# A gated recurrence with a routed low-rank expert layer: building the second chunk's tiles behind each product's sums

### What is the reference?

```python
xn = layernorm(x)                       # over features, eps 1e-5
r  = sigmoid(xn @ Wa.T + ba)            # 2048 x 2048 weights
i  = sigmoid(xn @ Wx.T + bx)
a  = exp(-8 * softplus(-Lam) * r)
u  = sqrt(1 - a**2) * (i * xn)
h_t = a_t * h_(t-1) + u_t               # a scan over the positions
# experts: rank 64, 8 of them, one is taken per position
probs = softmax(xn @ Wr.T + br);  e = argmax(probs);  g = max(probs)
ffn   = ((xn @ A[e].T) @ B[e].T) / 64 * g
out   = x + h + ffn
```

### Which lines change?

The plan gets a third list of steps, `late`, which runs after a product's `post` and not between `prep` and `post`. The builds, the later sums of the last 14 statistics tiles, the diagonals and most landings move to it. The first 18 of the 32 statistics tiles are read into `ch` buffers and summed during the experts' products of chunk 0 (items 7 to 13). The sets start 13 products earlier and come every 7 products in the first half and every 6 in the second; their stores stand one product later in the plan, relative to the build. The landings are issued by ScalarE's queue instead of GpSimd's, whose step of the same code is removed. The reloads are reordered, and chunk 1's first four products all come after chunk 0's last, both P1 first.

```diff
--- before.py
+++ after.py
@@ -80,12 +80,11 @@
             out += [] if last else [(c, u + 1, "P1")]
             out += [(c, u, "H3")] if y else []
             out.append((c, u, "P3"))
-            out += [(1, -2, "P1")] if last and c == 0 else []
             out.append((c, u, "P4"))
             if not last:
                 out.append((c, u + 1, "P2"))
             elif c == 0:
-                out += [(1, -2, "P2"), (1, -1, "P1"), (1, -1, "P2")]
+                out += [(1, e, n) for n in ("P1", "P2") for e in EU]
     return out
 
 
@@ -117,13 +116,15 @@
 
 
 ROLE = roles()
+ROWS_E = 18
 GATED = [(0, 0), (0, 1), (1, 0), (1, 1), (0, 2), (0, 3), (1, 2), (1, 3)]
 SPLITS = ((0, (0, 4)), (3, (6,)), (0, (5, 3)), (2, (2, 1)))
 
 
 def extras():
 
-    before, after = {}, {}
+
+    before, after, late = {}, {}, {}
 
     def put(where, q, *step):
         where.setdefault(q, []).append(step)
@@ -139,40 +140,45 @@
             put(before, q + n, "gated", c, n)
         for hp in range(8):
             put(after, AT[c, 2 * hp, "P2"], "bt load", c, hp)
+    for n in range(ROWS_E):
+        put(before, 7 + n // 3, "later load", n)
+        put(after, 8 + n // 3, "later sum", n)
     q = AT[0, 1, "P1"]
-    for n in range(32):
-        put(before, q + n * 3 // 4 - 1, "later load", n)
-        put(after, q + n * 3 // 4 + 1, "later sum", n)
-    put(after, q + 25, "roots")
-    for hh, q in ((0, q + 26), (1, q + 77)):
-        put(after, q, "diagonals", hh)
+    for n in range(ROWS_E, 32):
+        m = (n - ROWS_E) * 3 // 4
+        put(before, q + m - 1, "later load", n)
+        put(late, q + m + 1, "later sum", n)
+    put(late, q + 12, "roots")
+    for hh, q, period in ((0, q + 13, 7), (1, q + 71, 6)):
+        put(late, q, "diagonals", hh)
         put(before, q + 2, "spread", hh, 0)
         put(before, q + 3, "spread", hh, 1)
-        put(before, q + 4, "land", 8 * hh)
+        put(late, q + 3, "land", 8 * hh)
         for kt in range(8):
-            r, s = q + 6 + 6 * kt, 8 * hh + kt
+            r, s = q + 5 + period * kt, 8 * hh + kt
             for k in range(4):
-                put(after, r + k, "build", s, k)
-            put(before, r + 2, "keep", s, 0)
-            put(before, r + 2, "keep", s, 1)
-            put(before, r + 4, "keep", s, 2)
-            put(before, r + 4, "keep", s, 3)
+                put(late, r + k, "build", s, k)
+            put(before, r + 3, "keep", s, 0)
+            put(before, r + 3, "keep", s, 1)
+            put(before, r + 5, "keep", s, 2)
+            put(before, r + 5, "keep", s, 3)
             if kt < 7:
-                put(after, r + 3, "land", s + 1)
+                put(late, r + 4, "land", s + 1)
     last = UNITS - 1
-    for name, parts in (("P1", ((0, 0),)), ("P2", ((4, 0),)), ("P6", ((1, 0), (1, 1))),
-                        ("P5", ((5, 0),)), ("H1", ((0, 1), (5, 1))), ("P7", ((2, 0), (2, 1))),
-                        ("H2", ((4, 1),)), ("P3", ((6, 0), (6, 1))), ("P4", ((3, 0), (3, 1)))):
+    for name, parts in (("P1", ((0, 0),)), ("P2", ((4, 0),)), ("P6", ((1, 0),)),
+                        ("P5", ((5, 0),)), ("H1", ((0, 1), (1, 1))), ("P7", ((2, 0),)),
+                        ("H2", ((4, 1), (5, 1))), ("H3", ((2, 1),)),
+                        ("P3", ((6, 0), (6, 1))), ("P4", ((3, 0), (3, 1)))):
         for j, h in parts:
             put(after, AT[0, last, name] + 1, "reload", j, h)
-    return before, after
+    return before, after, late
 
 
 def plan():
 
     steps = []
     add = steps.append
-    before, after = extras()
+    before, after, late = extras()
 
     def item(q):
         add(("fetch", q + LA))
@@ -182,6 +188,7 @@
         add(("prep", q + LA))
         steps.extend(after.get(q, ()))
         add(("post", q))
+        steps.extend(late.get(q, ()))
 
     add(("constants",))
     for tb in range(2):
@@ -334,7 +341,7 @@
     wb_in = [sem(f"wb_in{j}") for j in range(8)]
     x_in = [[sem(f"x_in{tb}_{n}") for n in range(16)] for tb in range(2)]
     rt_in = [sem(f"rt_in{j}") for j in range(4)]
-    st_in = [sem(f"st_in{j}") for j in range(5)]
+    st_in = [sem(f"st_in{j}") for j in range(6)]
     land_in = [sem(f"land_in{j}") for j in range(2)]
     pair_out = [[sem(f"pair_out{j}_{n}") for n in range(2)] for j in range(2)]
     slot_in = [[sem(f"slot_in{j}_{h}") for h in range(2)] for j in range(7)]
@@ -420,6 +427,10 @@
     all_tiles = bass.AP(pa, 512, [[2816, 128], [512, 2], [256, 2], [1, 256]])
     all_means = bass.AP(pa, 0, [[2816, 128], [256, 2], [0, 2], [1, 256]])
     all_scales = bass.AP(bank[SCB], 0, [[512, 128], [256, 2], [0, 2], [1, 256]])
+
+    def later_tile(n):
+
+        return (ch[n % 6][:], n % 6) if n < ROWS_E else (T[(n - ROWS_E) % 5], (n - ROWS_E) % 5)
 
     def split_source(m):
         first, slots = SPLITS[m]
@@ -814,6 +825,8 @@
                 dst, v, last = {"P1": (S1B, u - 1, "P7"), "P6": (S2B, u - 1, "P3"),
                                 "P7": (S1B, u, "P2")}[name]
                 dst = dst[:]
+                if u == 0 and c == 0:
+                    q.wait_ge(dve_s["later", ROWS_E - 1])
                 if v >= 0:
                     q.wait_ge(dve_r["add", c, v, last])
                 elif c:
@@ -956,15 +969,34 @@
                         act_x.up("spread", hh), 1)
             elif k == "later load":
                 n = a[0]
-                if n >= 5:
+                m = n - ROWS_E
+                t, j = later_tile(n)
+                if n < 6:
+                    q.wait_ge(*split_of(0, 1, n))
+                elif m < 0:
+                    q.wait_ge(dve_s["later", n - 6])
+                elif m >= 5:
                     q.wait_ge(dve_s["later", n - 5])
-                elif n < 4:
-                    q.wait_ge(act_g["hi", 0, n], pool_g["lo", 0, n])
+                elif m < 4:
+                    q.wait_ge(act_g["hi", 0, m], pool_g["lo", 0, m])
                 else:
                     q.wait_ge(pe_made["X3", 7])
                 row = 1024 + n // 4 * 128
-                scalar.dma_start(T[n % 5], xin[row:row + 128, n % 4 * 512:n % 4 * 512 + 512]
-                               ).then_inc(st_in[n % 5].up("later", n, by=16), 16)
+                scalar.dma_start(t, xin[row:row + 128, n % 4 * 512:n % 4 * 512 + 512]
+                                 ).then_inc(st_in[j].up("later", n, by=16), 16)
+            elif k == "land":
+                s = a[0]
+                hh, kt = s // 8, s % 8
+                if kt == 0:
+                    q.wait_ge(pe_spread[hh, 1])
+                else:
+                    q.wait_ge(*[done["pair", s - 1, m] for m in (2, 3)
+                                for done in (act_x, pool_x)])
+                for tb in range(2):
+                    col = 1024 + tb * 512 + hh * 256
+                    src = xT[:, col:col + 256].rearrange("(h k p) n -> k p h n", h=2, k=8)
+                    scalar.dma_start(tiles(2 * tb, 1), src[kt]).then_inc(
+                        land_in[tb].up("land", s, by=16), 16)
...
```

More of the change, by code:

```diff
@@ L1285, in vector_program @@
                 n = a[0]
-                q.wait_ge(st_in[n % 5]["later", n])
-                stats(n // 4, n % 4, T[n % 5], "later", n)
+                t, j = later_tile(n)
+                q.wait_ge(st_in[j]["later", n])
+                stats(n // 4, n % 4, t, "later", n)
             elif k == "diagonals":
@@ L1404, in pool_program @@
                          "pair", s, m)
[L1405 to L1417, removed]
             elif k == "gated":
```

### What did one profiled run look like?

The page is one execution under the profiler, slowest core; times in us unless marked ns, Lnnn a source line. Parts: engine busy times, 40 slices in busy tenths (PEclk is TensorE's granted clock), DMA queues, the critical chain, the costliest instruction groups (busy, mean ns, idle before and its releaser), DMA issues.

```text
span 1686.2 us, 22898 instructions; the slowest of 8 cores (1672.2 to 1686.2 us)
## 1 busy us (share of the span) xinstructions
PE 1601.1 (95%) x7360; PEld 727.8 (43%) x7360; DVE 1010.4 (60%) x1027; ACT 698.7 (41%) x960; POOL 811.2 (48%) x446
## 2 busy tenths in 40 slices
PE   7879999999889899999988999999999999999997
PEld 3334544444334344444433445444444444444443
DVE  1783547676776958686847243646464646555555
ACT  3544343545234353535342223534344444444442
POOL 1694444445555647666644325343444444443431
PEclk9989999999999999999999999999999999999998
DMA  9101247846465554546459703323333333333331
GB/s 265 40 26 51 81 121 186 195 118 144 122 147 144 158 148 124 159 130 183 117 163 321 218 4 116 119 100 113 100 113 100 113 104 111 111 116 102 121 112 51
DMA packets 103446, 213.56 MB, mean 127 GB/s; under 512 B 10528, under 2 KB 43680, under 8 KB 101536
## 3 DMA queue, kind: packets, MB, share of 16 engines
q1 hardware_dynamic: 81584, 157.38, 31.4%
q10 hardware_dynamic: 19184, 46.32, 9.6%
q0 software_dynamic: 2560, 8.39, 2.6%
HBM read 176.40 MB, written 35.65 MB: 126 GB/s over the span
## 4 chain that ended last, share of the span: by engine, by line
PE 70%; DVE 9%; DMA 7%; issue 6%; POOL 3%; ACT 3%; ACTq 0%; DVEq 0%; SPq 0%; POOLq 0%
PE pb L715 58%; PE pb L664 7%; DMA pa<-xT 2%; POOL pa L1381 2%; PE pb L734 2%; PE pb L727 2%; DMA xs<-xd 1%; DMA xd<-pa 1%; POOL ring L1381 1%; DVE pa L1210 1%; DMA wf<-wu 1%; ACT pa L888 1%; DVE pa L1213 1%; DMA ring<-hgd 1%; ACT ring L1024 1%
## 5 line engine op out<-in xcount | busy, mean ns | idle before, releaser
L715 PE MATMUL pb<-xs,ring 128*128 128x512 f16 x6048 | 1338.0, 382 | 49.4 <-POOL ring L1381 23.6
L715 PEld LDWEIGHTS pb<-xs,ring 128*128 128x128 bf16 x6048 | 593.7, 98 | 776.7 <-issue 82.9
L1381 POOL TENSOR_TENSOR ring<-wf,ring 128x1024 bf16<-128x1024 f32 x244 | 561.6, 2307 | 702.8 <-ACT ring L1024 697.6
L1024 ACT ACTIVATE ring<-wf 128x1024 bf16<-128x1024 f32 x244 | 254.5, 1047 | 218.1 <-DVE wf L1190 77.7
L1054 DVE TENSOR_TENSOR ch<-ch,pb 128x512 f32<-128x512 f32 x96 | 65.7, 684 | 274.0 <-PE pb L715 206.3
L664 PE MATMUL pb<-ring,btb 128*128 128x512 bf16 x768 | 177.4, 381 | 0.6 <-DMA ring<-hgd 0.6
L821 ACT ACTIVATE ch<-pb 128x512 f32<-128x512 f32 x104 | 61.5, 591 | 251.3 <-PE pb L715 251.1
L664 PEld LDWEIGHTS pb<-ring,btb 128*128 128x128 bf16 x768 | 75.5, 98 | 92.0 <-issue 2.7
L1078 DVE TENSOR_TENSOR ch<-ch 128x512 f32<-128x512 f32 x64 | 68.1, 1064 | 50.3 <-ACT ch L848 44.5
L1381 POOL TENSOR_TENSOR pa<-pa 128x512 f16<-128x512 f32 x64 | 86.1, 1364 | 25.0 <-ACT pa L888 25.0
L1157 DVE TENSOR_TENSOR wf<-wf 128x1024 f32<-128x1024 f32 x34 | 62.4, 1834 | 38.4 <-POOL ring L1381 29.0
(11 more groups left out here) (116 smaller groups left out, 996.2 us busy)
## 6 DMA issues: line engine op xcount, KB each, us to landing
wf<-wu SPq DMA_DIRECT2D x142, 512.0 KB, 4.9
ring<-hgd ACTq DMA_DIRECT2D x64, 512.0 KB, 4.4
out<-ch SPq DMA_DIRECT2D x64, 256.0 KB, 3.2
ch<-xT SPq DMA_DIRECT2D x62, 256.0 KB, 6.6
xd<-pa SPq DMA_DIRECT2D x112, 128.0 KB, 3.3
xs<-xd SPq DMA_DIRECT2D x14, 1024.0 KB, 16.5
aux<-btu SPq DMA_DIRECT2D x32, 256.0 KB, 5.5
pa<-x ACTq DMA_DIRECT2D x32, 256.0 KB, 5.9
```

The costliest lines, as they stand in the source:

```text
L715: mm = tensor.matmul(bank[b][:], w[:, ks(kt)], xc(j, kt, lo_x), start=(start and kt == 0 and n == 0), stop=(stop and kt == 7 and n == 2), ...
L1024: scalar.activation(hilo(i)[0], wb[ROLE[c, u][SOURCE[name]]], AF.Copy).then_inc(act_w.up("hi", i), 1)
L1381: pool.tensor_tensor(dst, src, hi, ALU.subtract).then_inc(mark.up(*key_of), 1)
```

### How long did it take before?

| | |
|---|---|
| median of 3 runs | 1685.95 us |
| profiled execution, slowest core | 1687.75 us, span 1686.2 us |
| spans of the 8 cores | 1672.2 to 1686.2 us |
| TensorE matmuls busy | 1601.1 us (95%), 7360 matmuls |
| VectorE busy | 1010.4 us (60%) |
| GpSimd busy | 811.2 us (48%) |
| ScalarE busy | 698.7 us (41%) |
| mean granted TensorE clock of this core | 0.983 of full speed |
| DMA | 213.56 MB, mean 127 GB/s |

### Did it help?

The kernel now needs 0.81% less time.

The changed kernel took 1674.87 us (median of 7 runs, 1671.13 to 1680.32) against 1688.89 us for the kernel before in the same rounds. The ratio is 0.9919, with a 95% interval of 0.9894 to 0.9944: a gain of 0.8%, where 35 us (2.1%) were forecast.

The account below looks back on a forecast made before the run. TensorE was taken to bound the kernel; its idle and slow-clock time could be won. Sums 15, weights 7, reloads 8 and clock 9 made 39 us, less 4 for new waits: about 35 us, so 1651 us, range 1632 to 1673.

Parts of the forecast that it names:

- Sums ahead of builds: TensorE's waits for VectorE's sums, 400 to 1000 us: with builds behind the sums, about 15 of 17.6 us go.
- Weights during the builds: TensorE's waits for GpSimd's weights: landings leave GpSimd and sets stand wider apart, so 7 of 14.4 us go.
- Reloads: TensorE's waits for reloads, 400 to 1000 us: earlier reloads and products needing them later remove the 8 us.
- Clock: TensorE's granted clock, which falls in stretches that have gaps, gives back another 9 us.
- New waits: 4 us lost: VectorE takes 18 statistics tiles during the experts' products; ScalarE, issuing landings, waits there for GpSimd's splits.
- The strongest way to the other side: ScalarE, blocked on stores and landings, delays copies and weights; only sums and reloads gain: about 1668 us, within 2% (chance 0.45).

Follow-up runs that it names:

- the new order alone: The kernel before, with only builds, later sums, roots, diagonals and most landings moved behind a product's sums; 1684.78 us, ratio 0.9970.
- the rest of the change alone: The changed kernel with the late steps run ahead of a product's sums again, all else as changed; 1679.74 us, ratio 0.9946.

### Why was the prediction wrong?

The forecast was 1651 us, 35 us faster, as the sum of five terms: sums 15, weights 7, reloads 8, clock 9, less 4 for new waits. The kernel took 1674.87 us, 0.8% faster (ratio 0.9919, 0.9894 to 0.9944). In the profiled executions 26.7 us of TensorE's waits went and 17.5 us came; the net 9.2 us is about what their mean cores differ by (9.4 us). The gain comes from the sums and the weights, 18.6 us; what fell short of the forecast are the clock (by 9 us), the reloads (by 7 us), the new waits (by 7 us) and the sums (by 3 us). The waits below are means over the eight cores.

- **Sums ahead of builds: 15 us forecast, 11.6 us found.** Right in mechanism. TensorE's waits for VectorE's sums fell from 18.2 to 6.6 us. With the late steps put ahead of the sums again they were 15.6 us; with the new order alone in the kernel before they were 13.3 us and the kernel took 0.3% less. So the order works only together with the rest, most likely the wider spacing of the sets, which was not run by itself. This, with the next point, is the main cause of the measured gain.
- **Weights during the builds: 7 us forecast, 7.0 us found** (9.3 to 2.3). That the numbers meet is partly luck: the forecast was half of the 14.4 us of one core, where the mean core had 10.1 us. The reason given was half right: with the landings back on GpSimd this wait was still 3.1 us, and with the new order alone in the kernel before it was 6.1 us, so the order and the rest of the plan brought most of it, not GpSimd's relief.
- **Reloads: "Reloads that start earlier and products that need them later remove the 8 us". This step failed.** The wait for reloads did vanish (8.1 to 0.0 us), but a wait of 7.7 us for weights took its place in the same stretch. The forecast asked what the moved products need, and not what their move does to the preparation of the next ones. Two reads of 256 KB, for chunk 0's last additions, are issued behind reloads of 1 MB; they took 25 to 27 us to land before the change and 23 to 25 us after it, and VectorE stood for them in both kernels (3.7 to 6.4 us and 7.2 to 8.4 us by core). Before, the operations for the weights of chunk 1's first P6 ran ahead of these additions. With chunk 1's first product moved behind chunk 0's last, they ran behind them, and TensorE stood for the weights. With the two reads issued earlier (by 12.6 us on the slowest core), and nothing else changed, the late weights waited 1.0 us, the kernel took 1665.74 us, 9 us less, and the mean core 8.7 us less. That VectorE's wait for the reads was the cause is thus shown; that the order of products uncovered it is read from the plan and the two traces, not run by itself.
- **Clock: 9 us forecast, none found.** The granted clock, as a mean of the cores, went from 0.976 to 0.970 between 420 and 640 us, from 0.990 to 0.970 between 168 and 252 us, from 0.992 to 1.000 between 640 and 880 us, and stayed at 0.96 between 880 and 980 us. The two falls show nothing: the kernel with the two reads issued earlier, which is the same up to the last products of chunk 0, had 0.979 and 0.985 there. The forecast let the clock follow the sum of the waits, but the waits that went and those that came were not alike. In the slowest core before the change, the 4 us behind the six longest waits for sums (1.8 to 2.8 us) had a clock of 1.00 four times and 0.57 to 0.58 twice; behind its five waits of 3.1 to 6.4 us for weights, diagonals and reloads it was 0.50 to 0.63 each time, and after the change, behind the waits of 6.66 us for tiles and 6.95 us for late weights, 0.50. So waits went of which few had cost clock, and long ones came. With the two reads early, the 7 us wait was gone and the clock from 880 to 980 us was 1.00.
- **New waits: 4 us forecast, 10.6 us found** beside those weights: 5.8 for the experts' tiles (read back from DRAM for the experts' second product), 3.5 for the gates' rows (copied by VectorE during the experts' products), 1.3 for the diagonals (by which VectorE hands over the means and scales of chunk 1). Both sources were named, statistics on VectorE and landings in ScalarE's order, but the sizes were off. The first is shown: without the 18 tiles the gates' rows waited 3.0 us, as before the change; the kernel was no faster for it (1677.33 us). For the second, the part that hurt was the place in the DMA queue: a read behind two landings took 12.94 us, where the median is 4.4. Putting the landings back on GpSimd took this wait to 0.3 us, but waits for diagonals and sums rose by 4.9 us; on top of the early reads it left the sum of the waits as it was (26.7 against 26.5 us).

The strongest way to the other side, "stalls for weights stay and take the clock with them", came nearer in time (1668 us) with a wrong mechanism: the weights that stayed late were held up by VectorE, not by ScalarE. What ScalarE's queue did delay were the experts' tiles.

### What carries over to other kernels?

In a plan whose engines prepare products ahead, moving a product moves the place of a later product's preparation in every engine's order. Look at what it then stands behind: here, one product moved behind chunk 0's last put the next weights behind two additions that wait for reads of 256 KB, and 7.7 us of waits for weights replaced 8.1 us for reloads. The reads had been late before, but nothing hung on them; issuing them ahead of three reloads brought 9 us. Steps without a deadline belong behind the operations that free a bank, but that alone is not enough: order alone gave 0.3%, the rest of the change alone 0.5%. A wait that has another just behind it is worth less than its length: a wait of 6.1 us for tiles was removed and 4.9 us came back beside it, in the mean core. And where the slowest core is the metric, look at the cores one by one: that wait was 0.6 us on one core and 11.4 us on another.

### What did the runs show of the hardware?

After TensorE had stood 6.95 us at the end of chunk 0, it ran the next 5 us at half clock. The busy times of two stretches right behind that wait, in the changed kernel:

```profile
932.40:937.40 5.00, 5.00 (x12) 1.73 (x13) 5.00 (x5) 2.95 (x3) 2.97 (x2) 0.50 1.07 317
938.00:960.00 22.00, 22.00 (x103) 9.98 (x102) 0.48 (x1) 5.20 (x6) 13.01 (x6) 1.00 0.60 193
```

The granted clock was 0.50, the lower of the two levels (1.2 GHz), with 12 matmuls in 5 us, and then 1.00, with 103 in 22 us, 23 per 5 us. So the wait cost some 2.5 us on top of its length, an estimate from these two rows.

In the kernel before, the same view shows the 4 us behind waits of TensorE of 1.78, 2.75 and 6.36 us:

```profile
470.92:474.92 4.00, 4.00 (x19) 1.86 (x20) 3.72 (x4) 2.93 (x5) 2.18 (x2) 1.00 0.50 196
489.38:493.38 4.00, 4.00 (x11) 1.50 (x12) 3.30 (x4) 2.10 (x3) 3.42 (x4) 0.57 0.95 153
928.49:932.49 4.00, 4.00 (x10) 1.47 (x11) 0.00 (x0) 0.00 (x0) 0.00 (x0) 0.50 1.05 187
```

The clock stayed at full speed behind the first and fell behind the other two.

Moving the landings from ScalarE's queue to GpSimd's moved waits more than it removed them: TensorE's wait for the reads that had stood behind them fell from 6.1 to 0.3 us in the mean core, the sum of its waits by 1.9 us. The Trainium skill, "DMA: Bandwidth & Descriptors", section "Issuing engines are not separate DMA queues", says that transfers of all issuing engines run on the same 16 DMA engines; no run here tests that by itself, and what changed here was which read stood behind which.
